# An attention and expert-layer kernel: one mask matmul over all rows, another order of steps, zeros on TensorE

## The diff under test

Three things change beside the tables. The mask of a max or score bank, and the subtraction of the row maximum, are each one matmul over 128 rows where they were four over 32 rows (the weights hold zeros off the diagonal blocks). Each pair of routing-row transfers has a semaphore per half. The tables have another order and other banks on every engine: TensorE gets "idle" steps, which multiply zeros by zeros (`idle.n.2.512` is two matmuls of 512 columns, `idle.0.8.512` eight; 24 matmuls stand ahead of the first transposes, 4 later); the residual's transfer stands ahead of q's; the local maxima and scores stand between up projections. The step "idle" and the zeroed tile exist in the kernel before, where no TensorE step uses them.

```diff
--- before.py
+++ after.py
@@ -120,43 +120,45 @@
 
 
 PE = steps("""
- xT.0@0 vbias@1 xT.1@2 xT.2@3 q@4 k.2@5 k.0@6 gate@7 vn.0@0 up.5.gate@3 up.3.gate@4 up.2.gate@6
-v.1@7 up.0.gate@5 up.6.gate@0 k.1@1 v.3@4 up.8.gate@5 vn.1@2 up.3.up@7 v.0@3 v.2@4 up.5.up@2 up.2.up@1 vn.2@0
-cwT@6 max.1.0@3 max.1.1@7 max.2.0@4 max.2.1@6 max.0.1@2 v.4@0 up.4.gate@3 up.0.up@5 gmax.own.0.2@6,1
-gmax.x.0.0@7,0 up.8.up@2 up.7.gate@4 up.1.gate@1 up.4.up@2 up.6.up@7 up.1.up@4 up.7.up@6 gmax.own.1.0@3,1
-gmax.full.0.2@0,2 gmax.full.0.0@7,5 max.0.0@4 score.0.1@3 score.2.1@1 score.1.0@4 down.0@3 gmax.own.0.0@0,7
-gmax.full.1.2@6,4 score.2.0@2 score.0.0@5 score.1.1@0 gmax.own.1.2@6,2 gmax.full.1.0@7,1 gmax.x.0.2@4,5 pv.0@0
-pv.1@1 pv.2@7 down.2 down.5 qfull.0@2 qfull.1@6 down.8 gscore.1.0@0,5 gscore.0.2@4,1 gscore.0.0@7,2 down.3
-down.6 gscore.1.2@6,5 gscore.2.0@7,2 gscore.2.2@4,0 gpv.0@1 gpv.1 down.1 down.4 gscore.4.0@5,6 gscore.3.2@2,1
-gscore.3.0@7,0 gpv.2@4 down.7 gscore.4.2@5,6 gpv.3 gpv.4 fold.0@2 fold.1@1 proj.0@7 proj.1@0
+idle.3.2.512@0 idle.10.2.512@1 idle.1.2.512@2 idle.2.2.512@3 idle.8.2.512@4 idle.4.2.512@5 idle.6.2.512@6
+idle.9.2.512@7 idle.0.8.512@0 xT.0@1 idle.7.2.512@2 vbias@3 idle.5.2.512@4 k.0@5 q@6 xT.1@7 xT.2@0 gate@2
+k.2@4 vn.0@1 up.8.gate@6 up.8.up@2 up.3.gate@5 k.1@3 v.1@4 up.4.gate@0 up.2.gate@7 v.0@1 up.2.up@5 up.0.up@6
+up.1.gate@4 up.0.gate@3 up.7.gate@7 v.3@5 up.6.gate@3 vn.1@4 max.2.1@2 vn.2@7 max.0.1@1 cwT@3 max.1.0@5
+up.1.up@6 max.0.0@2 up.3.up@0 max.2.0@1 max.1.1@3 gmax.own.0.2@5,4 gmax.full.1.0@7,2 gmax.full.1.2@0,6
+up.4.up@1 up.5.gate@5 up.7.up@2 score.1.0@6 score.0.0@1 gmax.own.1.0@5,4 gmax.full.0.2@2,0 gmax.full.0.0@6,3
+score.2.1@1 v.4@7 gmax.own.1.2@3,5 gmax.x.0.0@1,6 score.2.0@7 up.5.up@2 v.2@1 up.6.up@3 score.0.1@7
+gmax.own.0.0@5,2 gmax.x.0.2@1,4 score.1.1@0 pv.0@7 pv.1@6 pv.2@4 qfull.1@1 qfull.0@0 down.7@2 down.5
+gscore.1.0@5,7 gscore.0.2@3,6 gscore.0.0@0,4 down.1 gscore.1.2@1,5 down.2 gscore.4.2@7,3 gscore.3.0@0,6
+gscore.3.2@5,4 gpv.1@1 gpv.0 down.6 down.0 gscore.4.0@5,4 gscore.2.2@0,6 gscore.2.0@7,1 gpv.3@3 down.3 down.4
+down.8 gpv.4 gpv.2 fold.0@1 fold.1@4 proj.0@7 proj.1@0
 """)
 
 SCALAR = steps("""
-ident small whi.4 repeat whi.6 whi.5 k16 wqkhi xh.0 whi.3 whi.2 xh.2 xT.0 k32 q k.0 xT.2 whi.0 whi.8 gate k.2
-xh.1 vnh.0 mask.late silu.3 silu.0 xT.1 silu.5 k.1 mask.win_max vg whi.7 silu.6 silu.2 identb whi.1 vnh.2 cwT
-wglobal silu.8 mask.win_score ones silu.7 silu.4 silu.1 score.0.1 score.1.0 score.2.0 score.2.1 score.0.0
-score.1.1 norm.0 norm.1 norm.2 qfull.0 qfull.1 gscore.1.1 gscore.0.0 gscore.0.1 gscore.0.2 gscore.1.0
-gscore.0.3 gscore.1.3 gscore.1.2 gscore.2.1 sums.0 gscore.2.0 gscore.2.3 gscore.2.2 gscore.4.0 gscore.4.1
-gscore.3.2 gscore.3.3 gscore.3.0 gscore.3.1 gscore.4.2 gscore.4.3 tz sums.1
+ident small k32 repeat k16 whi.4 wqkhi xh.0 whi.6 whi.2 xT.0 whi.3 whi.8 q xh.2 k.0 whi.0 gate whi.1 k.2 xh.1
+xT.2 whi.5 vnh.0 xT.1 silu.3 silu.8 identb whi.7 k.1 wglobal silu.2 mask.win_max silu.0 silu.1 silu.7 silu.6
+ones vnh.2 silu.4 cwT mask.late vg mask.win_score silu.5 score.1.0 score.0.0 score.2.1 score.2.0 score.0.1
+score.1.1 norm.0 norm.1 qfull.0 norm.2 qfull.1 gscore.1.0 gscore.1.1 gscore.0.2 gscore.0.0 gscore.0.3
+gscore.1.3 gscore.0.1 gscore.1.2 gscore.3.2 gscore.3.3 gscore.3.0 gscore.3.1 gscore.4.2 sums.0 gscore.4.3
+gscore.2.1 gscore.4.1 gscore.2.0 gscore.2.2 gscore.4.0 gscore.2.3 tz sums.1
 """)
 
 VECTOR = steps("""
-set.idle stats.0 stats.1 ln.0 ln.1 xl.0 xl.2 q k.0 xl.1 k.2 vnl.0 route.0 vbias route.1 v.1 route.2 v.3
-route.3 k.1 route.4 v.0 route.5 times.3 v.2 qx times.5 vnl.2 max.1.0 max.2.1 times.2 max.1.1 v.4 max.0.1
-max.2.0 gmax.own.0.3 times.8 gmax.x.0.0 gmax.own.0.2 gmax.x.0.1 times.4 times.6 times.0 times.1 gmax.own.1.0
-gmax.own.1.1 max.0.0 gmax.full.0.2 gmax.full.0.0 times.7 gmax.full.0.3 gmax.full.0.1 gmax.own.0.0
-gmax.full.1.2 gmax.own.0.1 gmax.full.1.3 gmax.full.1.1 gmax.full.1.0 gmax.own.1.3 gmax.own.1.2 gmax.x.0.3
-gmax.x.0.2 gtop lctx.0 lctx.1 z z2 ctx.0 ctx.1 out.0 out.1
+set.idle stats.0 stats.1 ln.0 xl.0 ln.1 q xl.2 k.0 vbias k.2 xl.1 route.0 vnl.0 route.1 route.2 route.3 v.1
+k.1 times.2 route.4 route.5 times.8 v.0 qx v.3 times.0 max.2.1 max.0.1 max.1.0 vnl.2 max.0.0 times.3 times.1
+max.2.0 gmax.own.0.2 gmax.full.1.1 gmax.full.1.3 times.4 gmax.own.0.3 times.7 gmax.full.1.2 max.1.1
+gmax.full.1.0 gmax.full.0.1 gmax.own.1.0 gmax.full.0.0 v.4 gmax.full.0.2 gmax.x.0.0 gmax.own.1.2 gmax.own.1.3
+times.5 v.2 gmax.own.1.1 gmax.full.0.3 gmax.x.0.1 gmax.x.0.3 gmax.x.0.2 gmax.own.0.1 gmax.own.0.0 gtop times.6
+lctx.1 lctx.0 z ctx.0 z2 ctx.1 out.0 out.1
 """)
 
 POOL = steps("""
-set.half set.low set.local_ends set.vg pow.0 pow.1 wqklo wlo.6 wlo.2 wlo.3 wlo.5 set.wglobal set.gtop wlo.4
-wlo.8 wlo.0 wlo.7 wlo.1 maxd.2.0 maxd.0.1 maxd.2.1 weigh.2 maxd.1.1 maxd.1.0 weigh.4 weigh.3 maxd.0.0 weigh.5
-weigh.7 weigh.1 weigh.6 weigh.8
+set.half set.low set.vg set.wglobal pow.0 pow.1 wqklo set.local_ends wlo.2 wlo.3 wlo.8 wlo.0 wlo.6 wlo.4 wlo.7
+wlo.1 wlo.5 set.gtop maxd.2.1 maxd.1.0 maxd.0.0 maxd.0.1 maxd.2.0 weigh.2 weigh.1 maxd.1.1 weigh.4 weigh.3
+weigh.5 weigh.7 weigh.6 weigh.8
 """)
 
 SYNC = steps("""
-x.0 x.1 halo up.1 wqkv wout up.0 up.2 planes q k.0 k.2 qstrips kstrips k.1 down cwT ostrips wrows xres out.0
+x.0 x.1 halo up.1 wqkv wout up.0 up.2 planes xres q k.2 k.0 qstrips kstrips k.1 down cwT ostrips wrows out.0
 out.1
 """)
 
@@ -353,7 +355,7 @@
         xres_loaded, planes_set = sem("xres_loaded"), sem("planes_set")
         q_written, k_written, o_written = sem("q_written"), sem("k_written"), sem("o_written")
         q_loaded, k_loaded, o_loaded = sem("q_strips_loaded"), sem("k_strips_loaded"), sem("o_strips_loaded")
-        cw_written, wrow_loaded = sem("cw_written"), [sem(f"wrow{i}_loaded") for i in range(NWP)]
+        cw_written, wrow_loaded = sem("cw_written"), [[sem(f"wrow{i}_{e}_loaded") for e in range(2)] for i in range(NWP)]
         is_set = {name: sem(f"{name}_set") for name in SET}
         wqk_hi_ready, wqk_lo_ready, repeat_ready = sem("wqk_hi_ready"), sem("wqk_lo_ready"), sem("repeat_ready")
         masks_ready, ones_ready, identb_ready = sem("masks_ready"), sem("vbd_ones_ready"), sem("identb_ready")
@@ -488,7 +490,7 @@
                         t = slice(EP * i // NWP, EP * (i + 1) // NWP)
                         for e in range(2):
                             sp.dma_start(wrow[I * e:I * (e + 1), t, :],
-                                         rows[e, t].unsqueeze(0).broadcast_to([I, EP // NWP, OWN])).then_inc(wrow_loaded[i], 16)
+                                         rows[e, t].unsqueeze(0).broadcast_to([I, EP // NWP, OWN])).then_inc(wrow_loaded[i][e], 16)
                 elif kind == "out":
                     u = s[1]
                     sp.wait_ge(res_ready, nth(VECTOR, s))
@@ -604,8 +606,7 @@
                     if lead:
                         pe.wait_ge(masks_ready, nth(SCALAR, ("mask", "win_max")))
                     ps = fill(s)
-                    for r in head_rows:
-                        over(ps[r, :], identb[r, r], max_win[r, p, :], start=True)
+                    over(ps[:], identb[:], max_win[:, p, :], start=True)
                     if lead:
                         pe.wait_ge(q_loaded, 16)
                     if lead:
@@ -628,11 +629,9 @@
                     if lead:
                         pe.wait_ge(q_loaded, 16)
                     ps = fill(s)
-                    for r in head_rows:
-                        over(ps[r, :], identb[r, r], score_win[r, p, :], start=True)
-                    for r in head_rows:
-                        blocks = maxd[r, g, PBLK * p:PBLK * (p + 1), :].unsqueeze(2).broadcast_to([HROWS, PBLK, 2, BLK])
-                        over(ps[r, :].rearrange("p (j a q) -> p j a q", a=2, q=BLK), const16("neghead")[r, r], blocks)
+                    over(ps[:], identb[:], score_win[:, p, :], start=True)
+                    blocks = maxd[:, g, PBLK * p:PBLK * (p + 1), :].unsqueeze(2).broadcast_to([P, PBLK, 2, BLK])
+                    over(ps[:].rearrange("p (j a q) -> p j a q", a=2, q=BLK), const16("neghead"), blocks)
                     for b, col, q, cols in local_spans(p):
                         k0 = BLK * b
                         for r in head_rows:
@@ -1209,7 +1208,8 @@
                                        const16("eye32").unsqueeze(1).broadcast_to([P, PBLK, BLK]), ALU.mult).then_inc(maxd_ready, 1)
                 elif kind == "weigh":
                     n = s[1]
-                    pool.wait_ge(wrow_loaded[NWP * TILES[n] // EP], 2 * 16)
+                    for e in range(2):
+                        pool.wait_ge(wrow_loaded[NWP * TILES[n] // EP][e], 16)
                     taken(pool, ("up", n, "up"))
                     pool.tensor_tensor(hid[:, n, :], hid[:, n, :], wrow[:, TILES[n], :], ALU.mult).then_inc(hid_ready, 1)
```

## The computation

```python
xn = _layernorm(x)
q, k, v = split(xn @ w_qkv + b_qkv)            # 16 heads of 8
# heads 0..3: causal over all 1024 positions; heads 4..15: causal, at most 32 back
scores = where(mask, -inf, q @ k.T * 8 ** -0.5)
s = concat(softmax(scores) @ v) @ w_out + b_out
scores = sigmoid(xf @ gate_w.T)                # 16 experts in 4 groups, 2 groups and 4 experts kept
cw = one_hot(topk_idx) * topk_w                # normalised, times 2.5
act = silu(einsum('nh,eih->nei', xf, Wg)) * einsum('nh,eih->nei', xf, Wu)
y = einsum('nei,ne,ehi->nh', act, cw, Wd) + shared_expert(xf)
g = silu(xf + y)
out = x + s * g
```

## Baseline

| what | value |
|---|---|
| time, median of 3 runs | 90.32 us (89.75 to 92.3) |
| time of the profiled execution | 89.94 us |
| span of its slowest core (core 2) | 88.2 us |
| spans of the 8 cores | 82.7 to 88.2 us |
| TensorE matmul busy | 66.7 us (76%), 1027 instructions |
| VectorE busy | 51.3 us (58%) |
| ScalarE busy | 43.8 us (50%) |
| GpSimd busy | 26.7 us (30%) |
| chain that ended last, by engine | TensorE 70%, issue 9%, VectorE 8%, DMA 5% |

### Profiler output for the unedited kernel

The page is one execution under the profiler, slowest core; times in us unless marked ns, Lnnn a source line. Parts: engine busy times, 40 slices in busy tenths (PEclk is TensorE's granted clock), DMA queues, the critical chain, the costliest instruction groups (busy, mean ns, idle before and its releaser), DMA issues.

```text
span 88.2 us, 2582 instructions; the slowest of 8 cores (82.7 to 88.2 us)
## 1 busy us (share of the span) xinstructions
PE 66.7 (76%) x1027; PEld 46.5 (53%) x1027; DVE 51.3 (58%) x135; ACT 43.8 (50%) x97; POOL 26.7 (30%) x42
## 2 busy tenths in 40 slices
PE   0000644999999999489999506999999999999940
PEld 0000512889878985376785304366965455447840
DVE  1258599134667589859899950075953950033760
ACT  2300930448764993990390200236598786986000
POOL 7342799205000033000889989500000000000000
PEclk9999999999999999999999997599999999999999
DMA  1988960206539727248979910000000000000002
GB/s 13 242 202 228 327 230 0 49 19 215 146 34 244 223 49 201 97 121 151 191 151 270 227 33 7 0 4 7 7 0 0 0 0 7 0 0 7 0 26 97
DMA packets 6396, 8.44 MB, mean 96 GB/s; under 512 B 1280, under 2 KB 4160, under 8 KB 6384
## 3 DMA queue, kind: packets, MB, share of 16 engines
q1 hardware_dynamic: 5808, 7.77, 35.7%
q10 hardware_dynamic: 576, 0.50, 2.1%
HBM read 7.04 MB, written 1.54 MB: 97 GB/s over the span
## 4 chain that ended last, share of the span: by engine, by line
PE 70%; issue 9%; DVE 8%; DMA 5%; POOL 2%; SPq 1%; POOLq 1%; DVEq 0%
PE bank L518 29%; PE bank L818 11%; PE bank L511 8%; PE bank L515 7%; PE bank L512 7%; DMA xin<-in_x 5%; DVE xin L963 5%; PE bank L581 3%; DVE sT L966 2%; PE bank L562 2%; POOL y L1186 1%; DVE st L1037 1%; SPq L430 1%; PE bank L591 1%; PE bank L592 1%
## 5 line engine op out<-in xcount | busy, mean ns | idle before, releaser
L931 ACT ACTIVATE prob<-bank 128x512 f32<-128x512 f32 (+1 forms) x26 | 12.7, 579 | 13.4 <-PE bank L518 13.4
L546 PE MATMUL bank<-k,xin 128*128 128x128 f32 (+1 forms) x9 | 3.4, 448 | 12.1 <-DVE xin L963 12.1
L1201 POOL TENSOR_TENSOR up_lo<-up_w,up_hi 128x256 fp32r<-128x256 f32 x9 | 6.4, 728 | 15.0 <-ACT up_hi L884 15.0
L1214 POOL TENSOR_TENSOR hid<-hid,wrow 128x512 f32<-128x512 f32 x8 | 10.0, 1265 | 1.0 <-DMA wrow<-cw_rows 0.9
L818 PE MATMUL bank<-hid,down_w 128*128 128x512 f32 x18 | 10.2, 680 | 0.0
L546 PEld LDWEIGHTS bank<-k,xin 128*128 128x128 f32 (+1 forms) x9 | 1.6, 181 | 13.5 <-issue 9.5
L511 PE MATMUL bank<-xh,up_hi 128*128 128x512 f32 x18 | 8.2, 458 | 0.0
L515 PE MATMUL bank<-xl,up_hi 128*128 128x512 f32 x18 | 7.8, 435 | 0.0
L952 ACT ACTIVATE hid<-bank 128x512 f32<-128x512 f32 x9 | 5.0, 598 | 5.6 <-PE bank L515 5.5
L512 PE MATMUL bank<-xh,up_lo 128*128 128x512 f32 x18 | 7.8, 434 | 0.0
L1116 DVE TENSOR_REDUCE mx_own<-bank 128x3 f32<-128x384 f32 x8 | 4.2, 550 | 5.9 <-PE bank L518 5.9
(11 more groups left out here) (162 smaller groups left out, 150.9 us busy)
## 6 DMA issues: line engine op xcount, KB each, us to landing
wrow<-cw_rows SPq DMA_DIRECT2D x8, 256.0 KB, 6.2
up_w<-in_w_up SPq DMA_DIRECT2D x3, 384.0 KB, 7.5
k_strips<-k_planes SPq DMA_DIRECT2D x1, 576.0 KB, 6.9
down_w<-in_w_down SPq DMA_DIRECT2D x1, 576.0 KB, 4.2
xin<-in_x SPq DMA_DIRECT2D x2, 256.0 KB, 3.7
q_strips<-q_planes SPq DMA_DIRECT2D x1, 512.0 KB, 6.2
k<-in_c ACTq DMA_DIRECT2D x1, 304.0 KB, 4.8
q_planes<-qk SPq DMA_DIRECT2D x1, 256.0 KB, 2.6
```

The costliest lines, as they stand in the source:

```text
L546: ins = pe.transpose(to, xin[0:n, CHUNKS[c][0] // P + i, :], ident[0:n, 0:n])
L931: freed(s, act.activation(prob_of(s)[:, 0:cols], full(act, s)[:, 0:cols], ACT.Exp, scale=Q_SCALE))
L1201: pool.tensor_tensor(up_lo[:, t], up_w[:, t], up_hi[:, t].bitcast(F32), ALU.subtract).then_inc(lo_ready, 1)
L1214: pool.tensor_tensor(hid[:, n, :], hid[:, n, :], wrow[:, TILES[n], :], ALU.mult).then_inc(hid_ready, 1)
```

## Expected

TensorE was taken to bound the kernel where the change acts, from 15.35 us to the end of the projections. 90.3 - 3.0 (TensorE's level) - 2.9 (standstill and lower clock after it) = 84.4 us, range 81.0 to 88.0.

## On the chip

The edit saved 5.1% of the run time.

The kernel after takes 86.0 us, the median of four runs (85.29 to 87.47), beside 90.4 us for the kernel before on the same chip. The ratio is 0.949, with a 95% interval of 0.937 to 0.962. The change makes the kernel 5% faster.

What follows compares the result with a forecast made beforehand.

Steps and rivals of the forecast that it cites:

- The level of TensorE: Projections before about 26.5 us: opening zeros make 512-column pieces take 0.23 for 0.43 us; 3.0 of 5.0 us counted.
- The standstills in the middle: Chain's 3.96 us stop plus 1.8 us of lower clock after it: new order gives TensorE work, half counted, 2.9 us.
- One matmul per mask: Max and score masks: almost nothing gained, as four 32-row matmuls already run side by side, next group 0.23 us later.
- Semaphores per half and the earlier residual load: Routing-row transfers and residual transfer: claimed to add no work; no time counted.
- The way to the other side: Opening zeros at 0.43 us delay transposes some 2.5 us, VectorE sets the middle: 92.5 us; slower given 0.06.

## Afterwards

### Why the prediction was right in its time and wrong in half of its reasons

The main cause of the gain is that the projections start sooner and run less at TensorE's lower level. The first piece of q or k starts at 12.0 us instead of 14.8 us (medians of the cores, with or without zeros), and from there to the local maxima TensorE is at the lower level for 3.4 us instead of 5.8 us; in the slowest core it is 1.4 us instead of 10.8 us. Two pieces of the change do it together: the zeros bring the level up before the work comes, and q and k, put directly behind the transposes of the core's own tokens, cut short the stretch of single waiting transposes in which the level falls again. The kernel before with just these two took 84.5 us (84.4 to 86.5) on a chip where the kernel before took 90.8 us (88.3 to 92.5 in all its runs) and the whole change 87.0 us (82.6 to 87.1).

The forecast was 84.4 us with 81.0 to 88.0; 86.0 us was measured, 1.6 us above the point.

- **The level of TensorE.** It was said that 10.8 us of matmuls before 26.5 us run at half speed, 5.0 us too long, and that 3.0 would come back. The mechanism was right. With the zeros taken out, the new kernel took 88.0 us where one that has them, and its masks in four pieces, took 85.9 us on the same chip, 2.1 us less; with the zeros alone put into the old kernel it gained 4.0 us (91.95 to 87.9). The 10.8 us were those of the slowest core; the other seven had 3.4 to 9.9 us. From slowest core to slowest core the local maxima start 5.0 us earlier (34.8 to 29.8), in the median of the cores 2.1 us (31.9 to 29.8), and part of both belongs to the earlier q and k. The chain of the new kernel runs over VectorE's routing steps from 18.4 to 25.3 us, which a faster TensorE does not shorten. The page "TensorE: Matmul & The Clock Gate" of the Trainium skill, section "What's actually happening", says that "the default state is throttled, and activity releases the throttle"; the traces agree, with 0.43 us for a 512-column piece until 21 us in one core without zeros and 0.23 us from 14.5 us in one with them.
- **What was not seen: the place of q and k.** The forecast did not speak of it. It took the zeros as enough to hold the level. They were not: in the old order with zeros five of eight cores fell back to a granted clock of 0.50 to 0.78 between 16 and 22 us. Moving q and k ahead took the time from 0.956 of the kernel before to 0.930 of it, 2.3 us (each by its own chip's runs of before); moving them back in the new kernel cost 6.0 us (87.0 to 93.0, with runs from 89.5 to 95.4). In that last kernel the other engines' tables were made for early q and k, so part of the 6.0 may be theirs. Early q and k shorten the fall and do not end it: seven of eight cores still lost the level, for 3.4 us each.
- **The standstills in the middle.** It was said that the new order gives TensorE work in the 3.96 us in which the chain stands still, 2.9 us with the level that falls after it. As a mechanism this step failed. The standstill is not a wait that other work could fill: TensorE stops in the middle of a step, between two matmuls of one kind that need nothing new, and goes on 1.2 to 1.7 us after a 16 KB packet of its instruction queue has landed. The new kernel has such standstills too (0.6 to 2.8 us in every core of one profiled execution, 1.1 to 2.0 us in four of eight cores of another). They did get shorter: the sum of all standstills over 0.55 us that no semaphore explains was 4.1 us in the median core before and 1.5 us after. The stretch from the local maxima to the local products shrank from 25.1 to 22.2 us in the median core, but only from 26.2 to 25.6 us from slowest core to slowest core. It was not the zeros (3.9 us with them alone in the old kernel); whether it was the order or the 54 mask matmuls fewer is open (3.2 us with masks in four pieces again, but on another chip).
- **What the middle is worth in time.** This is open too. The kernel with the old middle, zeros and early q and k has standstills of 2.7 to 4.4 us and took 84.5 us, where the whole change had a median of 87.0 us but a best run of 82.6 us. The middle of the eight spans was 78.4 to 81.0 us in the runs of the whole change and 81.0 to 81.6 us in those with the old middle. With an eighth of the routing rows' bytes (the weights of the other columns left out) six of eight cores had no standstill, and the new kernel took 81.3 us where it took 82.6 to 85.9 us uncut, on other chips.
- **One matmul per mask.** It was said to bring almost nothing, since four 32-row pieces run side by side. With four pieces again the kernel took 85.9 us, the same as the new kernel on another chip, though the middle of its eight spans was some 2 us longer.
- **Semaphores per half and the earlier residual load.** Said to add no work; neither was run alone.
- **The way to the other side.** Zeros that hold the transposes back, 92.5 us, did not happen: they ended at 7.9 us in the slowest core, and the first transpose came at 9.6 us against 9.3 us (medians over the cores), at 9.5 us without zeros.

The forecast time lay near in part by luck. In the slowest core, on which it was built, the early part gave 5.0 us where 3.0 were counted, with the help of q and k, to which nothing was given; the middle gave 0.7 us where 2.9 were counted.

### What to carry to other kernels

Read the start-to-start time of equal matmuls, not only the clock row: here 0.43 against 0.23 us showed a half level that the row called full. Zeros on an idle TensorE pay most if what follows is dense; look for the stretch where it waits operation by operation, and put work there that is ready. An idle stretch that begins in the middle of a step, with no semaphore in it, is not filled with work by another order: look at the instruction queue's packets and at what is on the DMA engines then. Look at all cores, too: a forecast from the slowest one's trace sizes a stretch that the others may have half as long.

### What the runs showed that was not expected

- The granted clock of the profile reads 1.00 until the first recorded change, even where 512-column pieces take 0.43 us (the kernel before, 16 to 26 us).
- In core 2 of the kernel before, five tiles are normalised by VectorE in 4.17 us while GpSimd makes subtractions beside it; in core 2 of the kernel before with zeros, where GpSimd was idle for nearly all of that time, in 1.37 us. The page "SBUF — State Buffer" of the Trainium skill, section "SBUF: two separate sides", tells of a port pair that these two engines hold in turn for a whole instruction; the alternating starts, 0.68 us apart, fit it, and no run here took GpSimd's work away alone. The transposes that wait there start 0.68 us apart as well.
- The slowest core sets the time, and cores of one execution differ in their standstills and in their level: in a run of the kernel after, seven cores had spans of 77.5 to 78.9 us and the eighth, with a standstill of 1.97 us, 80.9 us.
